# Attention: the causal mask of eight score blocks per group, written by ScalarE instead of multiplied in by TensorE

## What was changed

A unit that begins on the diagonal and is at most 128 columns wide (key blocks 3, first half, and 7, second half: 8 of 48 units per group) is "prefilled". After the exp of unit n, if unit n + 3 is prefilled, ScalarE waits for that exp to be finished and copies a float32 triangle (loaded once by DMA) into the bank. The score matmul of the prefilled unit waits for that copy, adds to the bank instead of overwriting it, and has no mask product behind it. The cost model of `woven` counts both, so the order of TensorE's work changes too.

```diff
+        diagonal = at("diagonal", 140.5, [P, 2 * P])
...
+        def prefilled(n):
+
+            if not 0 <= n < NK:
+                return False
+            a, z = queries(KEYED[n][0], KEYED[n][2])
+            return a == KEYED[n][0] * P and z - a <= P
+
+        MASKS = [sum(map(prefilled, range(n))) for n in range(NK + 1)]
...
-                main.append((("score", n), ((z - a) + P * (a == j * P)) * columns))
+                main.append((("score", n), ((z - a) + P * (a == j * P and not prefilled(n))) * columns))
...
                         scalar_free = max(scalar_free, clock + LATENCY) + 0.83 * (z - a) + 52
+                        if prefilled(what[1] + NBANK):
+                            a, z = queries(*KEYED[what[1] + NBANK][::2])
+                            scalar_free += 0.83 * (z - a) + 52
...
+            sp.dma_start(diagonal[:], g.causal_keys_in).then_inc(diagonal_loaded, 16)
...
-                at_least(pe, exped, G * NK + n - NBANK + 1)
+                if prefilled(n):
+                    pe.wait_ge(mask_written, G * MASKS[NK] + MASKS[n + 1])
+                else:
+                    at_least(pe, exped, G * NK + n - NBANK + 1)
                 last = nc.tensor.matmul(bank[:, 0:z - a], k_rows[buf][0:ROWS + 3, h, j * P:(j + 1) * P],
-                                        q_rows[buf][0:ROWS + 3, h, a:z], start=True, stop=a != j * P)
-                if a == j * P:
+                                        q_rows[buf][0:ROWS + 3, h, a:z], start=not prefilled(n), stop=a != j * P or prefilled(n), skip_group_check=prefilled(n))
+                if a == j * P and not prefilled(n):
 
                     last = nc.tensor.matmul(bank[:, 0:P], causal[:], ident_b[:], start=False, stop=True)
                 last.then_inc(scored, 1)
...
                     nc.scalar.activation(probs[j % 2][:, h, a:z], scores[n % NBANK][:, 0:z - a], ACT.Exp,
                                          scale=float(HD) ** -0.5).then_inc(exped, 1)
+                    if prefilled(n + NBANK):
+                        act.wait_ge(exped, G * NK + n + 1)
+                        if (G, MASKS[n + NBANK]) == (0, 0):
+                            act.wait_ge(diagonal_loaded, 16)
+                        a, z = queries(KEYED[n + NBANK][0], KEYED[n + NBANK][2])
+                        nc.scalar.copy(scores[n % NBANK][:, 0:z - a], diagonal[:, 0:z - a]).then_inc(mask_written, 1)
...
+        "causal_keys": np.hstack([np.tril(np.full((P, P), NEG, np.float32), -1), np.zeros((P, P), np.float32)]),
```

More of the change, by code:

```diff
@@ L1053, in qkv_and_attention @@
         ring, scores, o_bank = bank[0:3], bank[4:7], [bank[3], bank[7]]
-        tables_loaded = sem("tables")
+        tables_loaded, diagonal_loaded, mask_written = sem("tables"), sem("diagonal_loaded"), sem("mask_written")
         mv_ready, rstd_ready, xn_ready, xt_ready, hi_ready, lo_ready, v_projected, v_copied = (sem(n) for n in (
@@ L1711, in program @@
         g.x_loaded = [ctx.enter_context(nc.semaphore(f"x_loaded{i}")) for i in range(TILES // 4)]
+        g.causal_keys_in = ins["causal_keys"]
         g.cos_in, g.sin_in = ins["cos"], ins["sin"]
```

## What the kernel has to compute

```python
q = (x @ wq).reshape(b, s, H, HD)
k = (x @ wk).reshape(b, s, H, HD)
v = (x @ wv).reshape(b, s, H, HD)
...
scores = jnp.einsum('bqhd,bkhd->bhqk', q, k) * scale
causal = jnp.tril(jnp.ones((s, s), dtype=bool))
scores = jnp.where(causal[None, None], scores, jnp.finfo(scores.dtype).min)
probs = jax.nn.softmax(scores, axis=-1)
out = jnp.einsum('bhqk,bkhd->bqhd', probs, v).reshape(b, s, d)
return out @ wo
```

## The kernel as it stood

| | |
|---|---|
| Time, median of 3 runs | 1073.28 us (1071.82 to 1073.52) |
| The profiled execution: time, span | 1070.41 us, 1068.2 us |
| Busy over the span: TensorE | 1020.4 us (96%) |
| VectorE | 762.5 us (71%) |
| ScalarE | 564.8 us (53%) |
| Exp of the scores, L1461, x768 | 326.4 us busy; 144.8 us idle before, 133.6 of it put down to the mask product |
| Keyed scores, L1347, x768 | 224.7 us, mean 331 ns |
| Mask product, L1351, x512 | 108.0 us, mean 220 ns |
| Row maxima, L1591 and L1595 | 247.1 us x512 and 175.8 us x256 |

### Profiler output for the unedited kernel

One profiled execution on the slowest core, in us unless ns is written; L12 is line 12 of the kernel. 1 busy time (PEld: TensorE's weight loads), 2 busy tenths in 40 slices (PEclk: granted clock), 3 DMA queues, 4 the chain that ended last, 5 costly groups with the idle time before them and its releaser, 6 DMA issues. The chain is left out here.

```text
span 1068.2 us, 19077 instructions
## 1 busy us (share of the span) xinstructions
PE 1020.4 (96%) x6350; PEld 636.9 (60%) x6350; DVE 762.5 (71%) x2284; ACT 564.8 (53%) x1185; POOL 280.7 (26%) x509
## 2 busy tenths in 40 slices
PE   5999999999969999969999999999999999989998
PEld 4888778887758887523444444434444444338886
DVE  4777557766457667978888988888889888413564
ACT  3544454443213333244677777667776777772342
POOL 2554895443136664540000000000000000000131
PEclk8999999999979999988999999999999999999999
DMA  8501000000012345554354443334444430000012
GB/s 264 217 2 78 2 1 1 2 2 1 1 40 66 95 113 136 125 107 96 77 82 60 62 56 44 44 42 61 61 61 61 61 51 14 2 1 1 1 69 89
DMA packets 46604, 62.61 MB, mean 59 GB/s; under 512 B 12200, under 2 KB 24872, under 8 KB 46000
## 3 DMA queue, kind: packets, MB, share of 16 engines
q1 hardware_dynamic: 44736, 60.79, 27.7%
q10 hardware_dynamic: 1776, 0.66, 0.3%
HBM read 42.16 MB, written 18.87 MB: 57 GB/s over the span
## 5 line engine op out<-in xcount | busy, mean ns | idle before, releaser
L1461 ACT ACTIVATE att_probs<-att_bank 128x512 f32<-128x512 f32 (+3 forms) x768 | 326.4, 497 | 144.8 <-PE att_bank L1351 133.6
L1591 DVE CUSTOM_DVE_ANT_0 att_bank<-att_bank,att_behind 128x128 f32<-128x128 f32 (+3 forms) x512 | 247.1, 501 | 31.4 <-PE att_bank L1317 30.4
L1347 PE MATMUL att_bank<-att_q_rows,att_k_rows 99*128 99x512 bf16 (+3 forms) x768 | 224.7, 331 | 10.3 <-DMA att_q_rows<-att_neg_turned 5.7
L1317 PE MATMUL att_bank<-att_k_rows,att_q_rows 96*128 96x512 bf16 (+3 forms) x768 | 224.3, 334 | 4.8 <-DVE att_part_max L1591 3.1
L1595 DVE TENSOR_REDUCE att_part_max<-att_bank 128x1 f32<-128x512 f32 x256 | 175.8, 687 | 10.5 <-PE att_bank L1317 8.8
L1365 PE MATMUL att_bank<-att_probs,att_v_rows 128*32 128x512 f32 (+3 forms) x1536 | 160.4, 497 | 0.0
L1317 PEld LDWEIGHTS att_bank<-att_k_rows,att_q_rows 96*128 96x128 bf16 x768 | 65.8, 98 | 154.7 <-DVE att_part_max L1591 77.5
L1347 PEld LDWEIGHTS att_bank<-att_q_rows,att_k_rows 99*128 99x128 bf16 x768 | 73.6, 98 | 80.1 <-ACT att_probs L1461 45.2
L303 PE MATMUL ffn_y_bank<-w_hi,ffn_xt_lo 128*128 128x512 f32 x256 | 109.4, 427 | 2.2 <-DVE x L537 0.9
L1351 PE MATMUL att_bank<-att_ident_b,att_causal 128*128 128x128 bf16 x512 | 108.0, 220 | 0.0
L304 PE MATMUL ffn_y_bank<-w_lo,ffn_xt_hi 128*128 128x512 f32 x256 | 101.6, 397 | 0.0
(11 more groups left out here) (166 smaller groups left out, 1766.5 us busy)
## 6 DMA issues: line engine op xcount, KB each, us to landing
att_q_rows<-q_parts SPq DMA_DIRECT2D x96, 128.0 KB, 4.3
att_k_rows<-k_parts SPq DMA_DIRECT2D x96, 128.0 KB, 7.4
q_parts<-att_parts SPq DMA_DIRECT2D x48, 128.0 KB, 2.4
k_parts<-att_parts SPq DMA_DIRECT2D x48, 128.0 KB, 2.4
x<-in_L_attn_data SPq DMA_DIRECT2D x4, 1024.0 KB, 12.8
out<-x SPq DMA_DIRECT2D x16, 256.0 KB, 2.1
raw<-in_L_ffn_W_base SPq DMA_DIRECT2D x1, 1024.0 KB, 7.9
raw_mask<-in_L_attn_mask SPq DMA_DIRECT2D x1, 1024.0 KB, 8.0
```

Of the source, the lines that this page charges most:

```text
L1317: nc.tensor.matmul(bank[:, 0:w], q_rows[buf][0:ROWS, h, i * P:(i + 1) * P], k_rows[buf][0:ROWS, h, half * D:half * D + w], start=True, sto ...
L1347: last = nc.tensor.matmul(bank[:, 0:z - a], k_rows[buf][0:ROWS + 3, h, j * P:(j + 1) * P], q_rows[buf][0:ROWS + 3, h, a:z], start=True, st ...
L1461: nc.scalar.activation(probs[j % 2][:, h, a:z], scores[n % NBANK][:, 0:z - a], ACT.Exp, scale=float(HD) ** -0.5).then_inc(exped, 1)
L1591: nc.vector.tensor_tensor_reduce(out=bank[:, 0:w], in0=bank[:, 0:w], in1=behind[:, D - w:D], scale=1.0, scalar=NEG, op0=ALU.add, op1=ALU.m ...
```

## Forecast, written ahead of the run

It took TensorE's in-order program, 29.80 of 30 us busy, as the bound, so waits put into it cost. Sixteen groups losing 0.4 us make 6.4 us, about half hidden: +3 us, hence 1076.5 us, range 1068 to 1083.

## Measured

Run time stayed within half a per cent, up by 0.41%.

The kernel became slower: 1077.97 us median (1074.86 to 1079.13, 5 runs) against 1073.28 us (1071.82 to 1073.67, 5 runs). The ratio is 1.0041, with a 95% interval of 1.0022 to 1.0059. The profiled span went from 1068.2 to 1072.7 us.

The account below looks back on a forecast made before the run.

Parts of the forecast that it names:

- the main reason given: In key block 7 the copies stand between ScalarE's exps and delay scores and value product: 6.4 us lost over 16 groups.
- 0.48 us of TensorE per group is the most that can come back: Dropping eight mask products of 0.06 us each per group returns at most 0.48 us of TensorE, 7.7 us over the kernel.
- A copy takes about 0.33 us with its wait: Each added 128-column ScalarE copy, with the wait for the exp ahead, takes about 0.33 us, 2.6 us per group.
- ScalarE has 8.8 us idle in 30, so this fits by volume; its place is what hurts: ScalarE's idle 8.8 us hold the copies' 2.6 us per group, but in key block 7 they come between block 6's exps.
- The first exp of block 7 starts only near 719.9: With three copies after block 6's exps, the first exp of key block 7 starts only near 719.9 us.
- The last exp of block 7 ends about 0.4 us later: A fourth copy follows block 7's first exp; the last exp ends about 0.4 us later, delaying value product and next scores.
- Block 3 should come out even: In key block 3 the change should neither gain nor lose time.
- About half is hidden by rewoven maximum work and saved products: Of 6.4 us lost over sixteen groups, about half is hidden by reordered maximum work and dropped mask products, leaving +3 us.
- If the saved products come through in full, about 1067 us: Rival: VectorE's ring work fills the new waits, dropped products pay fully, about 1067 us; faster by over 0.2%: 0.27.

## Review

### Why the prediction came out as it did

The prediction, 1076.5 us in a range of 1068 to 1083 and more likely slower than not, held: the kernel took 1077.97 us against 1073.28, and the main reason given stands. Its terms were off, and the errors partly cancelled, so it was in part luck that the forecast lay only 1.5 us away: the loss in block 7 was put about twice too high, that in block 3 at nothing, and half of the sum was taken off for hiding that hardly came.

The main cause: in key blocks 3 and 7 ScalarE's stream has no room for all the copies, and TensorE's next scores and value products wait for the exps that stand behind them. The change puts eight copies per group into that stream. With the copies made into an unused place, all mask products kept and no score waiting for a copy, a group took 30.62 us against 30.23 before: the longer stream alone costs 0.39 us per group. Leaving out the eight products, with the scores waiting for the copies, brings back 0.06 us of it, and the change ends at 30.56 us.

The steps of the prediction, in short, and what was measured for each:

- *0.48 us of TensorE per group is the most that can come back.* Right as a ceiling. With products and copies both left out, 0.29 us came back per group and the kernel took 0.9966 of its time.
- *A copy takes about 0.33 us with its wait.* Nearly right: the four copies of block 7 take 1.19 us, 0.30 us each.
- *ScalarE has 8.8 us idle in 30, so this fits by volume; its place is what hurts.* Right, and the clearest result: with the mask copied for the first two narrow units of each block alone a group took 30.11 us, with the last two alone 30.68 us, against 30.23 before. Four copies each time; what differs is whether they fall ahead of the exps that TensorE waits for or between them.
- *The first exp of block 7 starts only near 719.9.* Right: it starts 2.38 us after the first exp of block 6, which in the time of before is 719.81. Three copies fit into the pause of 1.01 us there.
- *The last exp of block 7 ends about 0.4 us later.* The mechanism was right, the size too large: the value product behind it starts 0.17 us later, and with the change in key block 7 alone a group takes 0.19 us more.
- *Block 3 should come out even.* Here the prediction failed. ScalarE ran the eight exps of block 3 without a marked pause already before (3.19 us); with the two copies between them the block takes 3.45 us, the wait shows in the trace (0.40 us of TensorE, put down to the copy), and this block loses 0.14 us per group. Its idle time was counted for the whole group and not looked up for this block.
- *About half is hidden by rewoven maximum work and saved products.* That did not happen. TensorE's order is the same in 15 of 16 groups, so nothing was rewoven, and VectorE did less per microsecond. Of the 0.39 us that the longer stream costs, 0.06 came back. The measured loss is 0.33 us per group, 4.45 us over the thirteen groups of the steady stretch, where the prediction had 0.2 us net and 3 us over all sixteen.
- *If the saved products come through in full, about 1067 us.* Its own terms give 1073.28 - 7.7 = 1065.6 us; with neither products nor copies the kernel took 1068.18 us.

TensorE's busy time would not have told this. With the copies made aside TensorE shows 238.36 us busy of 240 in the stretch from 640 to 880 us, before 238.40, though it does the same matmuls per group and a group takes 0.39 us more:

```profile
640.00:880.00 240.00, 238.36 (x1821) 100.38 (x1820) 208.73 (x707) 183.25 (x454) 4.29 (x7) 1.00 0.38 52
```

The Trainium skill says of such a figure, in "Trainium Kernel Development and Optimization", Performance Expectations: "matmul busy time (the `TensorMatrix` row) is a bad metric for how close a kernel is to roofline, because matmuls are pipelined". This trace agrees: 99% busy in both kernels, with 0.39 us per group between them.

### What to carry to other kernels

Before work is moved from one engine to another, look at the idle time of the receiver at the very place where the work will stand, not at its share over the loop: here 8.8 us of 30 were idle, and the copies lost time all the same. An instruction put between two that others wait for delays all that follow in its stream, even if nobody waits for the instruction itself. And count what the giver really gets back: a 128-column product lasting 220 ns in the profile occupied 0.06 us of TensorE, and leaving out eight of them per group gave back 0.29 us with no copies in their place and 0.06 us with them.

### What the runs showed of the hardware

A ScalarE copy of 128 columns is mostly fixed cost: 269 ns at 128 columns and, with copies of twice the width, 376 ns at 256, so a straight line through the two, an estimate, leaves 162 ns at none. In the stream the next exp starts 0.20 us after the copy's start, before the copy has ended, while the copy starts 0.03 us after the end of the exp that it waits for. The Trainium skill, "ScalarE: Activation LUTs", What ACT_TABLE_LOAD costs, gives 186 ns + 0.833 ns per column for an ACTIVATE with immediate scale and bias, and an overlap of about 93 ns back to back; by that page 128 columns take an estimated 293 ns, 200 ns of them in a stream. The spacing agrees with the trace (0.20 us); the copy, which the trace lists as COPY and not as ACTIVATE, is somewhat shorter with its 269 ns.

The same copy took 269 ns into PSUM and, with the copies made into an unused place, 298 ns into SBUF; the difference did not show in the spacing, for the exp behind it again starts 0.20 us after the copy's start (726.91 to 727.11).

```profile
L1486 ACT COPY att_diagonal<-att_diagonal 128x128 f32<-128x128 f32 x80 | 23.8, 298 | 2.5
```
